# A decoder layer with routed experts: 21 blocks of 256 rows instead of 17, read from two block tables, and a reordered tail

## The edit

Four more pairs (`NP` 17 to 21) come from a second block table, made once all batches are routed; the first 17 still come from the first table, and the table of the single blocks becomes the third. `XB`, the number of row buffers, grows from 10 to 12. The up weights of a pair are split at the start of its own `bg` step instead of in the `bu` step before; the weighting of the down product moves from `bu` of the next pair to `bg` of the pair after that. The two adds of a pair wait only for the pair before, not for each other. The steps of the last batches stand in a new order, and the eight paddings are single steps. The relative bias is read from DRAM in four groups of heads, the last of them after the exchange of the first batch's queries. An expert's number is read once per engine and pair and then held in a register.

```diff
-XB = 10
-NP = 17
+XB = 12
+NP1, NP = 17, 21
@@ TAIL_ORDER
-warm:0 pv2 oc1 e15 p13 oc2 p12 e13 pf:-2 e12 pkg:10 ... pkg:15 warm:1 bt pfD:-2 pv3 oc3
-rcB:-2 x3T:-1 bg:0 otc x3Tc:-1 nrmc sc:-2 bu:0 onC rt:-1 oncc lg:-1 bg:1 woc re:-1 x2 st ln3 rcA:-1 rs3 x3 pf:-1
-pfD:-1 bu:1 add:0 add:1 bg:2 bu:2 add:2 add:3 x3T x3Tc rcB:-1 bg:3 rt lg sc:-1 re rcA bu:3 add:4 add:5 bg:4 bu:4
-add:6 add:7 pf pfD rcB sc blocks:5 bg:5 blocks:6 bu:5 add:8 add:9 blocks:7 blocks:8 bg:6 blocks:9 pads bu:6
-add:10 add:11 bg:7 bu:7 add:12 add:13 bg:8 bu:8 add:14 add:15 bg:9 bu:9 add:16 add:17 bg:10 bu:10 add:18 add:19
...
+p15 e14 warm pv2 oc1 e15 p13 oc2 p12 e13 pf:-2 e12 pkg:10 ... pkg:15 bt pfD:-2 rcB:-2
+x3T:-1 x3Tc:-1 pv3 oc3 bg:0 otc nrmc rt:-1 lg:-1 re:-1 sc:-2 bu:0 rcA:-1 onC oncc bg:1 woc st x2 ln3 rs3 pf:-1
+pfD:-1 rcB:-1 sc:-1 bu:1 x3 x3T x3Tc bg:2 add:0 add:1 rt lg re bu:2 rcA bg:3 add:2 add:3 pf pfD rcB sc blocks:5
+bu:3 blocks:6 bg:4 add:4 add:5 blocks:7 pad:0 bu:4 blocks:8 pad:1 bg:5 add:6 add:7 blocks:9 pad:2 bu:5 blocks:10
+pad:3 bg:6 add:8 add:9 blocks:11 pad:4 bu:6 blocks:12 pad:5 bg:7 add:10 add:11 blocks:13 pad:6 bu:7 blocks:14
+pad:7 bg:8 add:12 add:13 bu:8 bg:9 add:14 add:15 bu:9 bg:10 add:16 add:17 bu:10 bg:11 add:18 add:19 bu:11 bg:12
...
@@ SyncE
-                    for s0 in range(0, S, SK):
-                        skewed = bass.AP(skew.tensor, S - 1 - s0, [[H * U - 1, SK], [U, H], [1, T]])
-                        sp.dma_start(nbias[s0:s0 + SK, :, :], skewed).then_inc(s_nb, 16)
+                    for g in range(NG - 1):
+                        load_bias(g)
...
+                            if b == 0:
+                                load_bias(NG - 1)
@@ GpSimd
                     def add(j, x):
                         pool.wait_ge(s_yw, j + 1)
-                        if j:
-                            pool.wait_ge(s_add, 16 * j)
+                        if j >= 2:
+                            pool.wait_ge(s_add, 16 * (j - j % 2 if j < NFULL else j))
...
                         add(j, j % XB)
-                        if j + XB - 1 < NBLK:
-                            load(j + XB - 1, (j - 1) % XB)
+                        if j + XB - 2 < NBLK:
+                            load(j + XB - 2, (j - 2) % XB)
@@ ScalarE
                         elif step == "bg":
+                            weights_high(b, "uw", s_u2)
                             if b + 1 < NP:
                                 copy_pair(b + 1)
...
-                            for h in range(2):
-                                weigh_bias(2 * b + h)
+                            if b:
+                                for h in range(2):
+                                    weigh_bias(2 * b - 2 + h)
@@ VectorE
                         elif step == "bg":
+                            weights_low(b, "uw", s_uw, 2)
                             if b + 1 < NP:
                                 copy_low(b + 1)
-                                weights_low(b + 1, "gw", s_gw, 2)
+                            if b >= 2:
+                                weigh_pair(b - 2)
                         elif step == "bu":
+                            if b + 1 == NP1:
+                                dve.wait_ge(s_blocks, 2)
+                            if b + 1 < NP:
+                                weights_low(b + 1, "gw", s_gw, 2)
...
                             hidden_pair(b, 0)
                             hidden_pair(b, 1)
-                            if b + 1 < NP:
-                                weights_low(b + 1, "uw", s_uw, 2)
-                            else:
-                                weights(NFULL)
-                            if b:
-                                weigh_pair(b - 1)
```

More of the change, by code:

```diff
@@ L158, in decoder_layer @@
     NFULL = 2 * NP
-    assert NP <= -(-(2 * S * B1 - E * (2 * P - 1)) // (2 * P)) and NFULL < NBLK and XB % 2 == 0
+    assert all(n <= -(-(2 * S * b - E * (2 * P - 1)) // (2 * P)) for n, b in ((NP1, B1), (NP, B)))
+    assert NFULL < NBLK and XB % 2 == 0
     R = N + P
@@ L346, in decoder_layer @@
             total = s1("total", [1, 1])
-            NTAB = max(NFULL, NBLK - NFULL)
+            NTAB = max(2 * NP1, NFULL - 2 * NP1, NBLK - NFULL)
             tbl = s1("tbl", [1, 3, NTAB])
@@ L371, in decoder_layer @@
             s_skw = sem("bias_skewed")
-            s_nb = sem("bias_loaded")
+            s_nb = [sem(f"bias_loaded{g}") for g in range(NG)]
             s_dc = sem("dve_chain")
@@ L465, in decoder_layer, with expert_of @@
             filled_last = {n: max(k for m, k in place.values() if m == n) + 1 for n in "ABPQS"}
+            held = {}
+            def expert_of(eng, j):
+                if j < NFULL:
+                    j -= j % 2
+                if (id(eng), j) not in held:
+                    held[id(eng), j] = eng.value_load(blocks[0:1, 1, j:j + 1], min_val=0, max_val=E - 1)
+                return held[id(eng), j]
             def expert(eng, j):
-                e = eng.value_load(blocks[0:1, 1, j:j + 1], min_val=0, max_val=E - 1)
-                eng.wait_ge(s_pkg, 16 * sum(HALF) * (e + 1))
+                seen = (id(eng), j) in held
+                e = expert_of(eng, j)
+                if not seen:
+                    eng.wait_ge(s_pkg, 16 * sum(HALF) * (e + 1))
                 return e
@@ L496, in load_c, with load_bias @@
                         sp.dma_start(cin[b % 2][:, :, :], a["l_ctxT"][b]).then_inc(s_c[b % 2], 16)
+                    def load_bias(g):
+                        for s0 in range(0, S, SK):
+                            skewed = bass.AP(skew.tensor, HG * g * U + S - 1 - s0, [[H * U - 1, SK], [U, HG], [1, T]])
+                            sp.dma_start(nbias[s0:s0 + SK, HG * g:HG * (g + 1), :], skewed).then_inc(s_nb[g], 16)
                     load_x(0)
@@ L635, in add_and_load @@
                     def add_and_load(j):
-                        if j + XB - 1 == NFULL:
+                        if j + XB - 2 == 2 * NP1:
                             pool.wait_ge(s_blocks, 2)
-                            pool.wait_ge(s_pad, 16 * E)
-                            pool.wait_ge(s_spare, 16)
                             for q in range(2):
@@ L643, in add_and_load @@
                                 need(pool, s_sc[q], 32 * (B // 2))
+                        if j + XB - 2 == NFULL:
+                            pool.wait_ge(s_blocks, 3)
+                            pool.wait_ge(s_pad, 16 * E)
+                            pool.wait_ge(s_spare, 16)
                         add(j, j % XB)
-                        if j + XB - 1 < NBLK:
-                            load(j + XB - 1, (j - 1) % XB)
+                        if j + XB - 2 < NBLK:
+                            load(j + XB - 2, (j - 2) % XB)
                     for step, b in steps:
@@ L670, in _ @@
                             add_and_load(b)
[L671 to L676, removed]
+                        elif step == "pad":
+                            if b == 0:
+                                pool.wait_ge(s_padi, 1)
+                            pool.indirect_dma_start(
+                                out=xs[:, :], out_offset=bass.IndirectOffsetOnAxis(ap=padi[:, b:b + 1], axis=0),
+                                in_=pad[:, :], in_offset=None).then_inc(s_pad, 16)
                     for j in range(1 + max(b for step, b in steps if step == "add"), NBLK):
@@ L830, in down @@
                     def down(j):
-                        e = pe.value_load(blocks[0:1, 1, j:j + 1], min_val=0, max_val=E - 1)
+                        e = expert_of(pe, j)
                         pe.wait_ge(s_hh, j + 1)
@@ L868, in down_pair @@
                     def down_pair(k):
-                        e = pe.value_load(blocks[0:1, 1, 2 * k:2 * k + 1], min_val=0, max_val=E - 1)
+                        e = expert_of(pe, 2 * k)
                         pe.wait_ge(s_hh, 2 * k + 2)
@@ L1047, in silu @@
                         q = j % 2
-                        e = act.value_load(blocks[0:1, 1, j:j + 1], min_val=0, max_val=E - 1)
+                        e = expert_of(act, j)
                         act.wait_ge(s_g2, j + 1)
@@ L1081, in silu_pair @@
                     def silu_pair(k, half):
-                        e = act.value_load(blocks[0:1, 1, 2 * k:2 * k + 1], min_val=0, max_val=E - 1)
+                        e = expert_of(act, 2 * k)
                         act.wait_ge(s_g2, 2 * k + 1 + half)
@@ L1166, in _ @@
                             else:
-                                act.wait_ge(s_blocks, 2)
+                                act.wait_ge(s_blocks, 3)
                                 copy_in(NFULL)
@@ L1170, in _ @@
                                 silu_pair(b, half)
+                        elif step == "bu":
+                            if b + 1 == NP1:
+                                act.wait_ge(s_blocks, 2)
                             if b + 1 < NP:
@@ L1184, in _ @@
                             buffers_free(act)
```

(74 more changed lines are left out.)

15 lines of the change are left out of this document (7 added, 8 removed).

## What the kernel has to compute

```python
def reference(x, ctx_1024, ...):
    # self attention: 16 heads of 16, window 64
    scores = einsum('bhsd,bhtd->bhst', q, k) * SCALE + window_mask
    x = x + einsum('bhst,bhtd->bhsd', softmax(scores), v) @ W_out
    # cross attention: 16 heads of 16, T = 375
    scores = einsum('bhsd,bhkd->bhsk', q, k) + rel_bias[buckets]
    x = x + einsum('bhsk,bhkd->bshd', softmax(scores), v) @ Wo
    # experts: 8, two per row, 256 -> 512 -> 256
    topv, topi = top_k(softmax(xf @ router_w.T), 2)
    g = einsum('nd,edf->nef', xf, gate_w) + gate_b
    u = einsum('nd,edf->nef', xf, up_w) + up_b
    y = einsum('nd,ned->nd', probs, einsum('nef,efd->ned', silu(g) * u, down_w) + down_b)
    return x + y
```

## Baseline

| what | us |
|---|---|
| median of 3 runs (1262.06 to 1265.62) | 1263.49 |
| the profiled execution's own time | 1266.87 |
| its span | 1265.2 |
| TensorE busy | 1199.3 (95%) |
| VectorE busy | 878.9 (69%) |
| GpSimd busy | 821.8 (65%) |
| ScalarE busy | 757.8 (60%) |
| DMA queue of SyncE, share of 16 engines' span | 16.5% |
| DMA queue of GpSimd, share of 16 engines' span | 10.2% |

### Profiler output for the unedited kernel

How to read it: one execution, slowest core, us unless ns; L and a number is a source line. 1 busy time by engine, 2 the same in 40 slices (tenths; PEclk the granted TensorE clock), 3 DMA queues, 4 the chain that set the end, 5 groups by cost and what they waited for, 6 DMA issues and landing times. The chain is left out here.

```text
span 1265.2 us, 38012 instructions
## 1 busy us (share of the span) xinstructions
PE 1199.3 (95%) x13002; PEld 1044.3 (83%) x13002; DVE 878.9 (69%) x3837; ACT 757.8 (60%) x1867; POOL 821.8 (65%) x1594
## 2 busy tenths in 40 slices
PE   6799999999999999999999999998799899999996
PEld 4688888888888888888888888886688799899995
DVE  3467888888878888888888788888546455444442
ACT  3467666666666666666666666665545355455552
POOL 4576787777887777877778877676234644544432
PEclk8899999999999999999999999999789899999998
DMA  8511121111221111212112112115753333333321
GB/s 176 93 47 42 48 75 54 58 54 48 63 65 54 57 49 50 77 51 60 52 48 68 61 56 67 45 45 166 234 146 58 75 53 60 53 59 52 52 34 23
DMA packets 70606, 86.17 MB, mean 68 GB/s; under 512 B 25264, under 2 KB 57392, under 8 KB 70416
## 3 DMA queue, kind: packets, MB, share of 16 engines
q1 hardware_dynamic: 54432, 58.60, 16.5%
q0 software_dynamic: 15552, 25.05, 10.2%
q10 hardware_dynamic: 432, 0.10, 0.0%
HBM read 43.10 MB, written 20.95 MB: 51 GB/s over the span
## 5 line engine op out<-in xcount | busy, mean ns | idle before, releaser
L605 POOL TENSOR_SCALAR arena<-arena,mC 112x375 f32<-112x375 f32 x512 | 299.7, 598 | 57.4 <-DVE mC L1236 53.4
L1236 DVE CUSTOM_DVE_ANT_0 arena<-bank_S,arena 112x375 f32<-112x375 f32 x512 | 259.8, 541 | 48.0 <-PE bank_P L784 26.7
L611 POOL TENSOR_SCALAR arena<-arena 112x112 f32<-112x112 f32 x512 | 174.7, 359 | 83.9 <-DVE arena L1224 83.9
L631 POOL DMA_INDIRECT out<-y,xb x63 | 107.2, 1701 | 186.3 <-DVE y L1377 94.0
L784 PE MATMUL bank_Q<-ident,arena 112*126 112x112 f32 x858 | 133.8, 265 | 8.5 <-ACT pTC L1030 8.5
L1030 ACT ACTIVATE pTC<-bank_P 126x336 f32<-126x336 f32 x226 | 102.2, 452 | 42.5 <-PE bank_P L784 17.2
L784 PEld LDWEIGHTS bank_Q<-ident,arena 112*126 112x126 f32 x858 | 94.6, 141 | 29.1 <-ACT pTC L1030 19.5
L1224 DVE CUSTOM_DVE_ANT_0 arena<-bank_S,arena 112x112 f32<-112x112 f32 x512 | 102.1, 269 | 15.7 <-PE bank_S L714 15.6
L784 PE MATMUL bank_P<-ident,arena 112*126 112x112 f32 x678 | 108.6, 269 | 2.1 <-POOL arena L605 1.1
L1030 ACT ACTIVATE pTC<-bank_Q 126x336 f32<-126x336 f32 x222 | 100.7, 454 | 11.3 <-PE bank_Q L784 7.8
L784 PEld LDWEIGHTS bank_P<-ident,arena 112*126 112x126 f32 x678 | 75.2, 141 | 27.1 <-issue 17.5
(11 more groups left out here) (262 smaller groups left out, 3568.7 us busy)
## 6 DMA issues: line engine op xcount, KB each, us to landing
arena<-in_l_ctxT SPq DMA_DIRECT2D x32, 378.0 KB, 3.5
k<-k_low SPq DMA_DIRECT2D x64, 188.0 KB, 2.3
xb<-xs POOLq DMA_DIRECT2D x63, 129.0 KB, 3.5
q<-q SPq DMA_DIRECT2D x64, 112.0 KB, 2.1
arena<-in_L_ffn_gate_w SPq DMA_DIRECT2D x8, 512.0 KB
arena<-in_L_ffn_up_w SPq DMA_DIRECT2D x8, 512.0 KB
arena<-in_L_ffn_down_w SPq DMA_DIRECT2D x8, 512.0 KB
arena<-in_x SPq DMA_DIRECT2D x32, 112.0 KB, 2.0
```

Source lines behind the costliest of these rows:

```text
L605: pool.tensor_scalar(z[n % NZ][:, 0:T], z[n % NZ][:, 0:T], -1.0, mC[:, n:n + 1], ALU.mult, ALU.add).then_inc(s_u, 1)
L611: m = pool.tensor_scalar(sF[r][:, j, :], sF[r][:, j, :], -1.0, mF[:, r, j:j + 1], ALU.mult, ALU.add)
L631: pool.indirect_dma_start(out=out[:, :], out_offset=bass.IndirectOffsetOnAxis(ap=xb[x][:, D + 1:D + 2].bitcast(I32), axis=0), in_=y2[x % 2 ...
L1236: dve.tensor_tensor_reduce(out=z[n % NZ][:, 0:T], in0=bank[f"S{r}"][0:S, 0:T], in1=nbias[:, n, :], scale=1.0, scalar=3.0e38, op0=ALU.add, ...
```

## Expected

TensorE was taken to set the tail's pace; 5.6 + 6 + 5 + 3 - 1.5 = 18.1 us off 1263.5 gave 1245 us, 8 in 10 between 1232 and 1256, 0.90 faster.

## Measured

Faster: a run takes 2.5% less time than it did.

The changed kernel takes 1231.77 us, the median of 4 runs (1230.74 to 1233.23); the kernel before took 1264.41 us beside it. The ratio is 0.9745, with a 95% interval of 0.9726 to 0.9764: 32.6 us less. The profiled execution took 1233.23 us, its span is 1231.5 us.

What follows compares the result with a forecast made beforehand.

Steps and rivals of the forecast that it cites:

- Four pairs for eight single blocks: Tail: two single blocks cost 11.04 us, a 256-row pair 9.64; four more pairs save 4 x 1.40 = 5.6 us.
- The router steps of the late batches: 900 to 920 us: router steps one half-pair earlier recover 6 of 9.6 us of TensorE waiting and slow clock.
- The paddings one by one: 980 to 1000 us: paddings singly, with 12 buffers, recover 5 of 5.7 us in which TensorE was not busy.
- Nothing for the adds: Tail pairs: adds two at a time counted as no gain, since TensorE had no idle time at the serial pace.
- The places of the weighing and the up split: Opposite case: later up weights and padding/table steps cost about 1 us in each of 21 pairs, giving 1268 us; slower 0.05.
- Only two stretches of 20 us: TensorE's lost time was counted from 900 to 920 us (9.6 us) and 980 to 1000 us (5.7 us).
- The block table on VectorE: The extra block table adds short chained steps on VectorE, taken as a loss of 1.5 us.
- The bias by head groups: Start: a quarter of the bias comes after the queries' exchange, shortening the first cross scores' 5.81 us wait by 3 us.

Runs made afterwards that it cites:

- the stricter wait: Changed kernel with paddings in a row, serial adds, 10 buffers, one block less lead, and weighing waiting for both adds of the pair before: 1253.14 us, ratio 0.9967.

## Afterwards

### Why the direction was right and the gain too small

The main cause of the 32.6 us is that TensorE, which sets the pace of the experts' part, hardly waits any more while the pairs of 256 rows run. From the first pair through the switch to the single blocks its waits fell from 18.4 to 2.6 us, and the time lost to its slow clock, by an estimate from stretches of 2 us, from 10.8 to 0.5 us. Among the pairs this is worth 24.3 of the 33.7 us between the two profiled spans, at the switch 1.9 us; the four extra pairs are worth 5.6 us, and 2.0 us lie ahead of the first pair. The forecast had 18.1 us off, to 1245 us; the measured 1231.77 us lie just below 1232 us, the lower end of its range.

No single part of the change carries it. Undone one at a time in the changed kernel, and measured in one trace each from the first gate product to the end, the parts bring back: the paddings in a row 5.7 us, the old order of the late steps 6.3 us, 17 pairs 6.9 us, the old chain of adds and loads 7.1 us, the old places of the weighing and the up split 8.3 us. Together that is 34.3 us, where the whole change gave 31.7 us in that stretch. By the ratios of the times each lies about 4 to 6 us above the changed kernel, but these intervals overlap each other and that of the changed kernel itself (0.9726 to 0.9764). So the times alone do not show any one of the five; what shows them are the waits and longer steps that each trace has in a place of its own. Their sizes are good to some 2 us, as two traces differed by 1.7 us in a stretch where their kernels do the same, and their order among themselves is not shown.

Point by point:

- **Four pairs for eight single blocks, 5.6 us.** Right. The pitches stayed at 9.65 and 5.52 us, and with 17 pairs the kernel took 6.9 us longer in that stretch.
- **The router steps of the late batches, 6 of 9.6 us between 900 and 920 us.** Right in place and somewhat small: from the first gate to the first down product 9.0 us went. The term left out that the gate products of the first pair ran at a granted clock of 0.50 from 896 to 900 us. With the old order put back 6.3 us returned, and a wait of 3.89 us for the chosen experts with them.
- **The paddings one by one, 5 us.** The mechanism was right for the kernel before: the load behind the row was issued at 994.40 us and TensorE waited for it until 997.92 us; with the paddings spread and nothing else changed this wait of 5.3 us went. The size held about as well: 4.5 us (2.3 to 6.7) by the ratio of the times, between 5 and 6 us in the trace. In the changed kernel, whose loads run further ahead, a row of paddings delays no block, yet it still cost 5.7 us, by another way (below), which the prediction did not have.
- **Nothing for the adds.** This step failed. The prediction argued that TensorE was busy throughout at the serial adds' pace. The step it read this from, 921.56 to 931.20 us, holds only the first add, which began at 926.55 us. And adds one after another fill the whole pitch: with the old chain of adds and loads put back they take 9.66 us a pair, where TensorE takes 9.64, so nothing is left to catch up with after a delay. In that run VectorE waited 41.6 us for adds to land where the changed kernel waits 5.0 us, TensorE waited 1.82 and 1.76 us for weighed rows at the switch to the single blocks (0.50 us in the changed kernel), and 7.1 us came back.
- **The places of the weighing and the up split were counted only as a risk, of about 1 us of waiting in each of 21 pairs.** This step failed too: the wait did not come (2.1 us in all among the pairs), and the new places were a gain. In the kernel before, ScalarE stood 72.7 us, from 895 to 1085 us, at the weighing of the down bias, waiting for VectorE; in the kernel after 4.2 us, from 895 to 1100 us:

```profile
ACT dbw L1060 <- DVE y L1377: 72.7, 25, 6.8
```

```profile
ACT dbw L1084 <- DVE y L1402: 4.2, 1, 4.2
```

  That wait had looked harmless, as ScalarE was not the bound. But the steps of the late batches stood behind it: with the old places put back TensorE waited 5.09 us for normalised rows that ScalarE began only after such a wait of 5.31 us, and 8.3 us came back. The kernel before has the same form in its wait of 2.0 us for transposed rows, which ScalarE copied right behind such waits of 4.30 and 2.00 us. The Trainium skill says in "TensorE: Matmul & The Clock Gate", section "Architectural detail: the array is 16× 32×32, not 1× 128×128", that ScalarE and VectorE take their instructions strictly in order; the trace agrees for ScalarE, with these 5.31 and 5.09 us.
- **Only two stretches of 20 us were added up.** The waits were summed from 900 to 920 and from 980 to 1000 us. Between 931 and 978 us, outside both, the kernel before lost another 8.6 us over four steps of 9.64 us (931.20 to 978.37 us is 47.2 us, against 38.6), with the waits of 2.0 and 2.3 us in them; those were not in the sum.
- **The block table on VectorE, 1.5 us more.** Not seen: from 951 us on the down products come 9.64 to 9.65 us apart while the tables are made.
- **The bias by head groups, 3 us at the start.** Not shown. The wait before the first cross scores fell from 5.81 to 3.30 us, but they started at 48.43 instead of 48.23 us, since TensorE reached them later, at a lower clock (0.83 against 0.99 from 30 to 40 us); by 122 us the kernel after was 0.6 us ahead, by the first gate 2.0 us. The bias was not tried by itself, so what it gives is open; nor was the holding of an expert's number in a register, which the prediction left out.

### What to carry to other kernels

Where one engine sets the pace, add up all its waits over the whole stage, and for TensorE the slow clock behind each, rather than those of a stretch that looks bad; the pitch of an undisturbed step times the number of steps gives the loss at once. Look also at the long waits of the other engines, and ask what stands behind them in the same queue: a wait of ScalarE for VectorE cost nothing until a step that TensorE needed stood behind it. A serial chain that just fits into the pitch, as the adds did with 9.66 against 9.64 us, is not free: it has no room to catch up after any disturbance.

### What the runs showed of the hardware

A row of eight paddings on GpSimd's queue went with stalls of engines that do not read what it writes. All four kernels that have the row show, near it, a wait of ScalarE whose releaser is no engine of this core ("remote"); from 900 to 1100 us none of the six without the row shows one, the kernel before with spread paddings among them. The rows are of the kernel before, of the changed kernel with the row put back, of that with the old chain of adds as well, and of that with the stricter wait:

```profile
ACT uwR_high L1079 <- remote: 2.8, 1, 2.8
```

```profile
ACT gates L1111 <- remote: 7.1, 1, 7.1
```

```profile
ACT uwR_high L1102 <- remote: 5.7, 1, 5.7
```

```profile
ACT uwR_high L1102 <- remote: 5.3, 1, 5.3
```

In the second of these TensorE also issued a down product of 16 matmuls in small groups, over 8.7 us (959.60 to 968.30) instead of 3.5, with no releaser shown. From 952 to 965 us the DMA records of that run show packets of GpSimd's queue alone; the queues that the profile names "instruction" have packets up to 950 us and again from 968 us. That points to no cause by itself, as they are silent from 960 to 974 us in the changed kernel too, where nothing stalls. What held the engines is open.
